# A two-layer graph, attention and expert kernel: short tile first in the last combination, softmax and type one-hots in parts, destination loads ahead of the weights

## The edit

- Of each partition's edges 150 are scattered instead of 154; 241 are placed by matrix products.
- The one-hot of the types for stage 0 (`toh`) is made in seven parts of 64 columns, one ahead of the stage and the others every eight chunks. The preparation of weights and scales that stood behind it now stands ahead of the wait for the sorted records.
- The softmax steps of `mixb` are made in five parts of five tiles, one part to a chunk, and start at other chunk numbers.
- The first combination goes in groups of 1, 3, 3, ... tiles instead of 2, 3, 3, ..., 2.
- The last feature store ahead of stage 1 goes in four parts.
- The first two blocks of destinations of stage 1 are loaded ahead of the relation weights and the feature stores instead of behind the attention weights.
- In the last combination the tile of 53 rows comes first.

The lines that only move are cut from the diff at their old place.

```diff
@@ -21,7 +21,7 @@
...
 ELAST = EDGES - (P - 1) * EC
-SCAT = 154
+SCAT = 150
 CHUNK = 128
@@ -35,6 +35,7 @@
...
 NS = 10
+TG = 64
 PREFIX_AT, COLUMNS_AT = 4, 14
@@ -478,7 +479,7 @@
...
-        groups = [range(0, 2)] + [range(a, min(a + 3, T)) for a in range(2, T, 3)]
+        groups = [range(0, 1)] + [range(a, min(a + 3, T)) for a in range(1, T, 3)]
@@ -494,13 +495,20 @@
...
                 g = n * T + t
+                parts = 4 if g == 2 * T - 1 else 1
                 for j in range(4):
                     sp.wait_ge(s_he[j], g + 1)
-                sp.dma_start(hx_v[t], hst[:, g % 2, :, :]).then_inc(s_hst[g % 2], 16)
+                    if (j + 1) * parts % 4 == 0:
+                        rs = slice(2 * (j + 1) - R // parts, 2 * (j + 1))
+                        sp.dma_start(hx_v[t, :, rs, :], hst[:, g % 2, rs, :]).then_inc(s_hst[g % 2], 16)
+
+        def extra_stores(n, z):
+
+            return (3 if n >= 1 and z == 1 else 0) + (3 if n == 2 and z == 0 else 0)
...
             for z in range(2):
-                eng.wait_ge(s_hst[z], 16 * (((n + 1) * T + 1 - z) // 2 + (3 if n == 2 and z == (T - 1) % 2 else 0)))
+                eng.wait_ge(s_hst[z], 16 * (((n + 1) * T + 1 - z) // 2 + extra_stores(n, z)))
@@ -846,24 +854,24 @@
...
-                if c == 10:
+                if c == 8:
                     pe.wait_ge(s_v2p, 3)
...
                     done(nc.tensor.transpose(pb[7][:, P:P + 4], memk[:, :], ident[0:4, 0:4]))
-                if c == 25:
+                if c == 14:
                     pe.wait_ge(s_v2p, 4)
 ...
-                if c == 49:
+                if c == 41:
                     pe.wait_ge(s_v2p, 5)
                     done(nc.tensor.transpose(pb[6][:, 0:128], ctxs, ident[:, :]))
-                if c == 52:
+                if c == 45:
                     pe.wait_ge(s_v2p, 6)
@@ -1057,6 +1065,13 @@
...
+        def type_columns(g):
+
+            cs = slice(TG * g, min(TG * (g + 1), COLS))
+            nc.vector.tensor_tensor(toh[:, cs], typ[:, cs].unsqueeze(2).to_broadcast([128, cs.stop - cs.start, R]),
+                                    iota[:, 0:R].unsqueeze(1).to_broadcast([128, cs.stop - cs.start, R]), ALU.is_equal)\
+                .then_inc(s_toh, 1)
+
         def gather_dve(dve, n, ch):
@@ -1200,37 +1215,55 @@
...
-                if c == 4:
+                def group(first):
+                    return slice(U * (c - first), U * (c - first + 1))
+
+                if c == 1:
                     dve.wait_ge(s_qev, T)
                     ch(v.tensor_scalar(tmp[:, T - 1, 128:256], tmp[:, T - 1, 128:256], padneg, None, ALU.add))
-                    v.tensor_reduce(kmx, kv.rearrange("p t c -> p c t"), X, ALU.max).then_inc(s_v2p, 1)
-                if c == 10:
-                    ch(v.tensor_reduce(q4, qv, X, ALU.max))
-                if c == 15:
-                    v.tensor_tensor(qv, qv, q4b, ALU.subtract).then_inc(s_v2a, 1)
-                if c == 20:
+                if 1 <= c < 1 + TI:
+                    ch.step(v.tensor_reduce(kpart[:, c - 1, :], kv[:, group(1), :].rearrange("p t c -> p c t"), X, ALU.max))
+                if c == 6:
+                    ch.wait()
+                    v.tensor_reduce(kmx, kpart.rearrange("p g c -> p c g"), X, ALU.max).then_inc(s_v2p, 1)
+                if 7 <= c < 7 + TI:
+                    ch.step(v.tensor_reduce(q4[:, group(7)], qv[:, group(7)], X, ALU.max))
+                if c == 12:
                     dve.wait_ge(s_q, 2)
...
                     v.tensor_scalar(dg, ident[:, :], mcol, None, ALU.mult).then_inc(s_v2p, 1)
-                if c == 29:
-                    dve.wait_ge(s_q, 3)
-                    v.tensor_tensor(memk[:, :], memk[:, :], pb[6][0:4, 0:128], ALU.subtract)
-                    v.tensor_tensor(kv, kv, pb[6][:, 0:128].unsqueeze(1).to_broadcast([P, T, 128]), ALU.subtract)\
-                        .then_inc(s_v2a, 1)
-                if c == 35:
-                    dve.wait_ge(s_a2v, 1)
-                    ch(v.tensor_reduce(q4, qv, X, ALU.add))
+                if 13 <= c < 13 + TI:
+                    ch.wait()
+                    last = v.tensor_tensor(qv[:, group(13)], qv[:, group(13)], q4b[:, group(13)], ALU.subtract)
+                    if c == 12 + TI:
+                        last.then_inc(s_v2a, 1)
+                if 18 <= c < 18 + TI:
+                    if c == 18:
+                        dve.wait_ge(s_q, 3)
+                        v.tensor_tensor(memk[:, :], memk[:, :], pb[6][0:4, 0:128], ALU.subtract)
+                    last = v.tensor_tensor(kv[:, group(18)], kv[:, group(18)],
+                                           pb[6][:, 0:128].unsqueeze(1).to_broadcast([P, U, 128]), ALU.subtract)
+                    if c == 17 + TI:
+                        last.then_inc(s_v2a, 1)
+                if 27 <= c < 27 + TI:
+                    if c == 27:
+                        dve.wait_ge(s_a2v, 1)
+                    ch.step(v.tensor_reduce(q4[:, group(27)], qv[:, group(27)], X, ALU.add))
+                if c == 32:
+                    ch.wait()
                     ch(v.reciprocal(qs, qs))
-                if c == 41:
-                    v.tensor_tensor(qv, qv, q4b, ALU.mult).then_inc(s_v2a, 1)
-                if c == 47:
+                if 33 <= c < 33 + TI:
+                    last = v.tensor_tensor(qv[:, group(33)], qv[:, group(33)], q4b[:, group(33)], ALU.mult)
+                    if c == 32 + TI:
+                        last.then_inc(s_v2a, 1)
+                if c == 39:
                     dve.wait_ge(s_q, 4)
...
                     v.scalar_tensor_tensor(ctxs, pb[7][:, 0:128], rden, bmask[:, :], ALU.mult, ALU.mult).then_inc(s_v2p, 1)
-                if c == 51:
+                if c == 43:
                     dve.wait_ge(s_q, 5)
                     v.tensor_copy(ctxT, pb[6][:, 0:128]).then_inc(s_v2p, 1)
-                if c == 54:
+                if c == 47:
                     dve.wait_ge(s_q, 6)
@@ -1300,6 +1333,7 @@
...
             q4b = q4.unsqueeze(3).to_broadcast([P, T, 4, 32])
+            kpart = stage[:, :, 0:128]
             if n == 1:
@@ -1314,6 +1348,8 @@
...
                     onehot(c + OHN)
+                if n == 0 and c % BT == 0 and 0 < c // BT <= (COLS - 1) // TG:
+                    type_columns(c // BT)
                 if n == 0:
@@ -1370,7 +1406,7 @@
...
                     if b == 0:
-                        act.wait_ge(s_hst[j % 2], 16 * (T + j // 2))
+                        act.wait_ge(s_hst[j % 2], 16 * (T + j // 2 + extra_stores(1, j % 2)))
                     act.wait_ge(s_pm, 5 * j + b + 1)
@@ -1429,10 +1465,10 @@
...
-                    if c == 19:
+                    if c == 18:
                         act.wait_ge(s_v2a, 1)
                         ac.activation(tmp[:, :, 0:128], tmp[:, :, 0:128], ACT.Exp).then_inc(s_a2v, 1)
-                    if c == 34:
+                    if c == 24:
                         act.wait_ge(s_v2a, 2)
@@ -1461,11 +1497,12 @@
...
                 act.wait_ge(s_gid, 1)
-                act.wait_ge(s_toh, 1)
                 act.wait_ge(s_zr, 16)
...
                         act.wait_ge(s_sg, c - GR + 1)
+                    if c % TG == 0:
+                        act.wait_ge(s_toh, c // TG + 1)
                     ac.activation(G[:, c % GR, D:GW], toh[:, c, :], ACT.Copy).then_inc(s_tc, 1)
@@ -1669,18 +1706,20 @@
...
                 return
-            for t in range(T):
-                dve.wait_ge(s_ch[t % 8], 16 * (t // 8 + 1 + (TI if t % 8 < U else 0)))
-                combine(dve, 1, t, yg[1][:, t % 8])
+            for i, t in enumerate(last_order):
+                dve.wait_ge(s_ch[i % 8], 16 * (i // 8 + 1 + (TI if i % 8 < U else 0)))
+                combine(dve, T + i, t, yg[1][:, i % 8])
             dve.wait_ge(s_cmbd, HEAD + (n + 1) * T)
-        def combine(dve, n, t, y):
+        last_order = [T - 1] + list(range(T - 1))
+
+        def combine(dve, done, t, y):
...
                 .then_inc(s_cm1, 1)
-            dve.wait_ge(s_cm1, n * T + t + 1)
+            dve.wait_ge(s_cm1, done + 1)
             nc.vector.scalar_tensor_tensor(xt, y[0:rows, 1, :], pw[0:rows, 1, t:t + 1], xt, ALU.mult, ALU.add)\
@@ -1753,6 +1792,15 @@
...
                 combine_loads(sp, k)
+            def load_destinations(b):
+                if b >= 2:
+                    sp.wait_ge(s_ohT, b - 1)
+                sp.dma_start(dbc[:, b % 2], dl_d.rearrange("(n c) e -> n (c e)", c=BT)[b].partition_broadcast(128))\
+                    .then_inc(s_dbc[b % 2], 16)
+
+            sp.wait_ge(s_dls, 16)
+            for b in range(2):
+                load_destinations(b)
             gnn_weights_sp(sp, 1)
@@ -1760,14 +1808,6 @@
...
                 sp.dma_start(wo1[:, k], wout1.rearrange("(j p) n -> p j n", p=128)[:, 2 * k:2 * k + 2, :]).then_inc(s_wm, 16)
-            sp.wait_ge(s_dls, 16)
...
             def store_second(j):
@@ -1777,7 +1817,7 @@
...
-            for b in range(5):
```

(50 more changed lines are left out.)

## What the kernel has to compute

```python
x  # [3125, 256];  src, dst, etype: [50000]
# layer 0
xn = layernorm(x)
hx = einsum('ni,rio->rno', xn, W)                      # 8 types
agg = segment_sum(hx[etype, src], dst)
g = agg * 0.5**0.5 + h_bias + (xn @ W_loop) * 0.5**0.5
q, k, v = split(rmsnorm(xn, g_pre) @ w_qkv)            # 4 heads of 32
k, v = concat(mem_k, k), concat(mem_v, v)
q = softmax(q, over the 32) * 32**-0.5                 # per node and head
k = softmax(k, over the nodes)                         # per feature
m = rmsnorm((q @ (k^T v)) @ w_out + b_out, g_out) + xn
x = x + g + m
x = x + sum over the top 2 experts of w * (relu(ln(x) @ W1 + b1) @ W2 + b2)
# layer 1
xn = layernorm(x)
y = rgcn(xn, comps[0], bases[0], roots[0], biases[0])  # mean by node and type
y = rgcn(relu(y), comps[1], bases[1], roots[1], biases[1])
x = x + y + galerkin_attention(xn)                     # 8 heads of 64
x = x + sum over the top 2 experts of w * (gelu(ln_e(x) @ W1 + b1) @ W2 + b2)
```

## Where the time went without the edit

| what | value |
|---|---|
| time, median of 3 | 2894.93 us (2891.92 to 2896.76) |
| the profiled execution's own time | 2890.31 us |
| its span | 2888.5 us |
| mean granted TensorE clock | 0.93 |
| TensorE matmul busy | 2444.2 us (85%) |
| VectorE busy | 1606.2 us (56%) |
| GpSimd busy | 1575.2 us (55%) |
| ScalarE busy | 757.9 us (26%) |
| 1245 gathers `Gf<-hx_d,gid` on GpSimd | 1192.1 us busy, 605.1 us idle before |
| chain that ended last | TensorE 40%, DMA 8%, VectorE 7%, issue 3%, GpSimd 2% |

### One profiled run, no edit

One profiled execution on the slowest core, in us unless ns is written; L12 is line 12 of the kernel. 1 busy time (PEld: TensorE's weight loads), 2 busy tenths in 40 slices (PEclk: granted clock), 3 DMA queues, 4 the chain that ended last, 5 costly groups with the idle time before them and its releaser, 6 DMA issues.

```text
span 2888.5 us, 39766 instructions
## 1 busy us (share of the span) xinstructions
PE 2444.2 (85%) x9584; PEld 1593.6 (55%) x9584; DVE 1606.2 (56%) x4935; ACT 757.9 (26%) x2284; POOL 1575.2 (55%) x1662
## 2 busy tenths in 40 slices
PE   7999788778766998996898988888887874999994
PEld 3344355444435886444555555544545553888883
DVE  7755565867765324635666766577776764111113
ACT  3599422222312222220111111111110112232331
POOL 1377677777762552004777777577777771222220
PEclk9999899798877999998999999999999896999997
DMA  5311233334444776535556556433334443665665
GB/s 198 132 60 60 83 106 106 102 108 120 120 117 144 230 239 198 196 146 184 181 174 190 172 171 192 140 106 105 106 106 116 124 120 102 208 220 204 205 216 182
DMA packets 210660, 432.24 MB, mean 150 GB/s; under 512 B 39760, under 2 KB 129678, under 8 KB 201006
## 3 DMA queue, kind: packets, MB, share of 16 engines
q1 hardware_dynamic: 131528, 234.19, 24.2%
q0 software_dynamic: 75440, 192.81, 22.7%
q10 hardware_dynamic: 3510, 3.20, 0.3%
HBM read 326.29 MB, written 103.77 MB: 149 GB/s over the span
## 4 chain that ended last, share of the span: by engine, by line
PE 40%; DMA 8%; DVE 7%; issue 3%; POOL 2%; DVEq 1%; ACT 1%; SPq 0%; POOLq 0%; ACTq 0%
PE pb L698 9%; PE pb L990 7%; PE pb L977 7%; DMA Gf<-hx_d,gid 6%; PE pb L731 5%; PE pb L422 4%; PE pb L764 2%; POOL Gf L632 2%; PE pb L770 1%; DVE xc L1106 1%; DVE oh L1076 1%; DMA hst<-y_d 1%; PE pb L815 1%; PE pb L708 1%; PE pb L752 1%
## 5 line engine op out<-in xcount | busy, mean ns | idle before, releaser
L632 POOL DMA_INDIRECT Gf<-hx_d,gid x1245 | 1192.1, 957 | 605.1 <-issue 412.8
L698 PE MATMUL pb<-Gf,oh 128*128 128x256 f32 (+1 forms) x2490 | 790.7, 426 | 241.5 <-DMA Gf<-hx_d,gid 154.0
L698 PEld LDWEIGHTS pb<-Gf,oh 128*128 128x128 f32 x2490 | 451.6, 203 | 532.5 <-issue 230.5
L1106 DVE TENSOR_TENSOR xc<-xc,pb 128x264 f32 (+1 forms) x830 | 349.2, 421 | 292.9 <-PE pb L698 266.7
L1076 DVE TENSOR_SCALAR oh<-iota,dstl,inv 128x128 f32<-128x128 f32 x830 | 300.6, 363 | 0.1
L1024 ACT ACTIVATE moe<-pb,parT 128x256 f32<-128x256 f32 (+1 forms) x384 | 170.0, 447 | 424.7 <-PE pb L977 419.3
L660 POOL DMA_INDIRECT y_d<-moe,desr x112 | 111.9, 999 | 264.9 <-DVE moe L1638 241.2
L1106 DVE TENSOR_TENSOR accb<-accb,pb 128x256 f32 x415 | 173.1, 417 | 136.8 <-PE pb L698 121.5
L654 POOL DMA_INDIRECT moe<-xn_d,tokr x112 | 108.9, 972 | 249.7 <-PE pb L965 150.4
L1859 POOL DMA_INDIRECT rec_d<-accb x154 | 154.8, 1005 | 152.2 <-DVEq L2155 102.9
L731 PE MATMUL pb<-tmpb,xT 128*128 128x512 f32 x400 | 197.5, 619 | 0.5 <-ACT xT L1368 0.5
(11 more groups left out here) (373 smaller groups left out, 3232.5 us busy)
## 6 DMA issues: line engine op xcount, KB each, us to landing
hx_d<-hst SPq DMA_DIRECT2D x74, 1024.0 KB
tmpb<-in_L_ffn_W_dram SPq DMA_DIRECT2D x32, 1024.0 KB, 5.5
accb<-in_L_ffn_W_dram SPq DMA_DIRECT2D x32, 1024.0 KB, 5.9
Gf<-hx_d,gid POOLq DMA_INDIRECT x1245
tmpb<-in_L_ffn_W_dram SPq DMA_DIRECT2D x32, 512.0 KB, 4.1
accb<-in_L_ffn_W_dram SPq DMA_DIRECT2D x32, 512.0 KB, 4.5
moe<-dl_d SPq DMA_DIRECT2D x52, 256.0 KB, 3.7
b2c<-in_L_ffn_b_dram SPq DMA_DIRECT2D x64, 128.0 KB, 5.6
```

The source lines that it names most:

```text
L632: nc.gpsimd.indirect_dma_start(G[:, q, 0:D], None, hx2_d if n == 2 else hx_d, bass.IndirectOffsetOnAxis(gid[:, c:c + 1], axis=0)).then_inc ...
L698: nc.tensor.matmul(pb[bank[c % len(bank)]][:, 0:width], oh[:, k % OHN, :], G[:, q, 0:width], start=True, stop=True).then_inc(s_sg, 1)
L1106: v.tensor_tensor(at, at, pb[bank[c % len(bank)]][:, 0:width], ALU.add).then_inc(s_acc, 1)
```

## Forecast, written ahead of the run

GpSimd issuing gathers was taken to pace the first edge stage; 5 + 3.2 + 2.5 + 4 + 3 + 0.5 = 18 us, less 1 us, gave 17 us and 2878 us, range 2867 to 2888 us.

## Measured

The kernel needs nearly the same time, 0.41% less.

The changed kernel takes 2880.94 us (median of 5 runs, 2876.38 to 2888.25), the kernel before 2894.93 us (median of 5 runs, 2891.25 to 2896.76). The ratio is 0.9959, 95% interval 0.9946 to 0.9971: 0.4% faster, about 12 us by the ratio and 14 us by the medians.

What follows compares the result with a forecast made beforehand.

Steps and rivals of the forecast that it cites:

- main step: First edge stage: GpSimd issuing gathers sets the pace, at 1.21 us each; five gathers are 6 us lost.
- small first group: First combination: a smaller first group of tiles gains 0.5 us.
- The softmax in parts: First edge stage: softmax in parts of a fifth gives back most of 6 us lost in gathers, 5 us.
- The type one-hots in parts: Start of the first edge stage: the one-hot of types in parts frees 3.2 us of GpSimd.
- Four scatters fewer: Wait for the sorted records: shortened by at most 5 us at 1.26 us a scatter, counted as 2.5 us.
- The short tile first in the last combination: Last combination: the short tile's bytes overlap work and a spread store replaces its own of 4.4 us; 3 us.
- The destinations loaded early: Start of the second edge stage: only the third block is awaited, message one-hots start near 1329; 4 us.
- the store in four parts: Start of the second edge stage: gathers may start 2.5 us sooner, hidden behind the early destinations' gain.
- more instructions: Whole kernel: 1 us taken off the summed gains.
- The way to the other side: Parts hold GpSimd equally, TensorE waits at softmax, last combination stalls, VectorE idles 6 us longer: about 2903 us; slower 0.03.

## Afterwards

### Why the prediction was right in its main step, and where it was wrong

The forecast was 2878 us, 0.6% faster, with a range of 2867 to 2888 us; 2880.94 us were measured. The direction and most of the gain came from the right place, but one term had the wrong sign, one was too small and one is unproven; that the total lies so near the forecast is in part luck, because the scatters gave about 2 us more than was counted while the small first group took 6 us.

**The main cause: GpSimd issues the gathers of stage 0 sooner and is held up less.** The forecast said that GpSimd paces this stage, at 1.21 us a gather, and counted every lost gather as lost for good. That held: with four scatters of edges fewer, the one-hots of the types in parts and the two softmax operations on the queries in parts, and nothing else of the change, the kernel took 2883.07 us against 2894.73 us, ratio 0.9957 (0.9943 to 0.997), and the last gather of stage 0 started at 843.05 us, as in the changed kernel (843.12 us; before 852.75 us). The changed kernel's own ratio is 0.9959 (0.9946 to 0.9971).

**The softmax in parts, forecast 5 us.** From gather 140 to the last, the changed kernel took 346.07 us, and other variants with the whole softmax in parts 344.7 to 345.8 us. With the softmax left whole it took 349.34 us in the kernel before and 350.63 us in a variant with the same stage 0: the gain is 3 to 6 us. The forecast took all long operations of VectorE for the cause. It is mainly two of them. Three operations of stage 0 held a gather, and they are the three long ones with both inputs in SBUF: the type one-hots (4.13 us for one gather), the subtraction (3.38 us) and the multiplication (4.20 us) on the queries, against 0.95 us for an undisturbed gather. The variant with the same stage 0 shows it again (4.13, 4.13 and 3.98 us). A subtraction of the same size with an input in PSUM (3.47 us) and reductions of up to 5.53 us held none. With only the subtraction and the multiplication of the softmax in parts this stretch took 345.52 us in one variant and 347.36 us in another, and the longest gather beside their parts was 1.26 and 1.59 us. The Trainium skill, page "SBUF — State Buffer", section "Who interferes with whom", says that VectorE and GpSimd share one pair of SBUF ports as an exclusive lock, and that an instruction of VectorE with two SBUF inputs contends with one of GpSimd that reads SBUF, while a reduction on trn2 never does. The traces agree: 3.38 and 4.20 us beside two such operations, 0.95 us beside the reductions.

**The type one-hots in parts, forecast 3.2 us.** From the use of the records to gather 8 the way shrank from 17.61 us to 14.62 us, 3.0 us.

**Four scatters fewer, forecast 2.5 us.** Here the term was too small. The use of the sorted records moved from 320.77 us to 316.68 us, 4.1 us, of which 3.5 us lie after the first scatter. Over all traces, it came 208.4 to 211.0 us after the first scatter with 154 scatters (three traces) and 203.8 to 206.5 us with 150 (five), 4.8 us less on average, near four times the 1.26 us of a scatter. The forecast had halved this for the last feature store and four more one-hot columns close behind. Neither held the records back: in all eight traces the use follows the end of the last scatter by 4.3 to 4.5 us. VectorE's wait for the records fell from 11.30 us to 0.64 us in part because the preparation now fills it, but that preparation gains no time that can be seen.

**The short tile first in the last combination, forecast 3 us.** From the last scatter of expert results to the end of the span the kernel before took 39.52 us, the changed kernel 36.55 us: 3.0 us. In the kernel before, the DMA engines moved little while VectorE waited 4.74 us for the tile of 53 rows (GB/s in 40 slices of 1.1 us from 2845 us on):

```profile
GB/s 0 0 0 0 119 6 267 237 180 333 324 294 323 380 382 383 381 384 375 379 384 384 381 384 384 383 381 383 379 282 147 136 23 24 7 0 15 14 20 0
```

At 380 GB/s the 16 DMA engines are over 90% busy; 23 to 24 GB/s are a sixteenth of that, one engine's share. The Trainium skill, page "DMA: Bandwidth & Descriptors", section "Why a DMA increments its semaphore by 16 and not by 1", says that such a transfer is split over the largest number of engines, at most 16, that divides the slowest dimension; for 53 rows, a prime, that is one. The trace agrees with one. At the head the transfer is still slow: 7.2 us from the first issue to its addition, where a tile of 128 rows took 2.7 us there, so that VectorE waits 10.21 us. But the other loads run beside it. No run here loaded the short tile in another shape.

**The small first group, forecast 0.5 us gained: it cost 6 us.** This is the step that failed. It counted only VectorE's one addition and normalisation less in the first group. But TensorE transposes tile 1 ahead of the products of tile 0, so with one tile in the first group it waits for the three of the second: 8.54 us from the first addition to the first product instead of 5.24 us. And the last group grew from two tiles to three, with the slow load of the short tile as its third load and no longer its second. TensorE waited 1.91 us there instead of 0.58 us, which put the next product 1.3 us later, and then started four matmuls 0.85 us apart instead of 0.43 us, at a granted clock of 0.50 (1.2 GHz), where the kernel before kept 1.00 (2.4 GHz): another 1.7 us. The forecast had neither. With the old groups in the changed kernel the way from the first addition to the end of the last feature product was 184.28 us, with the new ones 190.56 us.

**The destinations loaded early, forecast 4 us at the start of stage 1, with the gain of the store in four parts hidden behind it.** The one-hots do start sooner, 13.34 us after the last feature product instead of 18.47 us; 2 us of that are the first gather, which the store in four parts brings forward (4.50 us instead of 6.52 us), and 3 us the early destinations. Whether the 3 us last is open: the gathers keep at least 1.5 us of them until gather 50, but none can be seen from gather 150 on, and the stage took 529 to 533 us from the first gather to the last with the destinations ahead and 528 to 530 us with them behind; but with the destinations alone put behind again the kernel had a ratio of 0.9977 (0.9966 to 0.9989) instead of 0.9959 (0.9946 to 0.9971).

**The sum.** 9.6 us at the end of stage 0, 2.0 us of the store and 3.0 us at the end, less 6.1 us of the groups, make 8.5 us by the traces of before and after; the ratio gives 12 us (8 to 16 us). The difference has the size of what the destinations may bring, and of the scatter between traces: in a variant whose stage 0 is that of before, the last gather started at 858.36 us instead of 852.75 us, and measured against that trace the 9.6 us would be 15 us. No run separates the 1 us that the forecast took off for more instructions. Everything outside stage 0, alone, had a ratio of 0.9995 (0.9985 to 1.0004): the gains there and the loss of the groups nearly cancel. The way to the other side that the forecast named, a stall of all slots in the last combination, exists as a wait of 10.21 us instead of 5.67 us at its head, but is outweighed by the tail that it removes.

### What to carry to other kernels

Where GpSimd's gathers pace a stage, look in its timeline for single gathers several times as long as the median, and at what VectorE runs beside them: only the few operations named there need to be cut up or moved, and the other long ones can stay whole. Before the first batch of a pipeline is made smaller, read what the consumer asks for ahead of its first step, and what the regrouping does to the last batch. Put a transfer that is slow for its shape where others can run beside it.

### What the runs showed of the hardware that was not expected

An operation of VectorE on 3200 elements a partition with both inputs in SBUF held a gather of GpSimd to 3.38 to 4.20 us, and one of the same length with an input in PSUM did not (0.95 us). In parts of 0.82 us it held single gathers for up to 1.59 us, and more than half of the gathers beside a part took under 1.0 us, so that the parts together held up less than the whole. One idle time of TensorE of 1.91 us between products, ahead of which it had worked without a gap for over 50 us, was followed by 3 us at a granted clock of 0.50; after one of 0.58 us the clock stayed at 1.00.
